# Transposing a layer's gathered rows one pass earlier, in a four-layer graph kernel

## What was changed

The gathers under the last dense pass go into a ring of 4 groups instead of into whole-length buffers. Two steps behind them, TensorE turns the own rows into one PSUM bank, ScalarE copies them to `own_t`, TensorE turns the other rows into the same bank, and VectorE copies them to `other_t`. The last number of each part is the place within a step of four node groups. GpSimd waits for both turns before it fills a ring slot again. `layer2_ends` reads `own_t` and `other_t` and no longer turns or copies. In `attention`, TensorE projects group k - 1 before it turns group k, and ScalarE's part `leaks` goes before `copies`.

```diff
-def ahead_stage(nc, semaphore, sh, t, o, own, other):
+def ahead_stage(nc, ctx, semaphore, c, sh, t, o, own_t, other_t):
...
+    own, other = (ctx.enter_context(nc.sbuf_tensor("ah_" + k, [128, 4, GT, 128], F32)) for k in ("own", "other"))
+    turned = ctx.enter_context(nc.psum_tensor("ah_turned", [128, 512], F32))
...
             if reused(g, 4):
                 pool.wait_ge(gathered[k], r * 32 * GT)
+                pool.wait_ge(own_turned, g - 3)
+                pool.wait_ge(other_turned, g - 3)
...
-                        out=to[:, at], out_offset=None, in_=t["x2"],
+                        out=to[:, k, j, :], out_offset=None, in_=t["x2"],
...
-        def finish():
-            for k in range(4):
-                pool.wait_ge(gathered[k], 32 * slot_tiles(sh, k, 4))
-        return [(0, gather, 0)], finish
-    return {"gpsimd": gpsimd}
+        return [(0, gather, 0)], None
+
+    def tensor(pe):
+        def turn_own(g, k, r, tiles):
+            pe.wait_ge(gathered[k], r * 32 * GT + 32 * tiles)
+            if reused(g, 1):
+                pe.wait_ge(other_out, g)
+            for j in range(tiles):
+                last = pe.transpose(turned[:, j * 128:(j + 1) * 128], own[:, k, j, :], c["ident"][:, :])
+            last.then_inc(own_turned, 1)
+
+        def turn_other(g, k, r, tiles):
+            pe.wait_ge(own_out, g + 1)
+            for j in range(tiles):
+                last = pe.transpose(turned[:, j * 128:(j + 1) * 128], other[:, k, j, :], c["ident"][:, :])
+            last.then_inc(other_turned, 1)
+        return [(2, turn_own, 0), (2, turn_other, 2)], None
+
+    def scalar(act):
+        def copy_own(g, k, r, tiles):
+            act.wait_ge(own_turned, g + 1)
+            act.activation(own_t[:, g * GE:g * GE + tiles * 128], turned[:, 0:tiles * 128], ACT.Copy).then_inc(own_out, 1)
+        return [(2, copy_own, 1)], None
+
+    def vector(dve):
+        def copy_other(g, k, r, tiles):
+            dve.wait_ge(other_turned, g + 1)
+            dve.tensor_copy(other_t[:, g * GE:g * GE + tiles * 128], turned[:, 0:tiles * 128]).then_inc(other_out, 1)
+        return [(2, copy_other, 3)], None
+    return {"gpsimd": gpsimd, "tensor": tensor, "scalar": scalar, "vector": vector}
...
# attention
-                edge_rings(pe, sh, (0, turn), (1, project))
+                edge_rings(pe, sh, (1, project), (0, turn))
...
-                edge_rings(act, sh, (0, copies), (1, leaks), (3, logs), (3, invert), (2, exps), (0, masks), (5, square))
+                edge_rings(act, sh, (1, leaks), (0, copies), (3, logs), (3, invert), (2, exps), (0, masks), (5, square))
...
# layer2_ends: xa_t, xb_t are now the whole own_t, other_t, read at g * GE
-                def turn(g, k, r, tiles):
...
-                edge_rings(pe, sh, (0, turn), (1, gaps), (2, edge), (3, combine), unrolled=True)
+                edge_rings(pe, sh, (0, gaps), (1, edge), (2, combine), unrolled=True)
...
-                    act.activation(xa_t[:, k, 0:n], turned_a[:, 0:n], ACT.Copy)
-                    act.activation(xb_t[:, k, 0:n], turned_b[:, 0:n], ACT.Copy).then_inc(x_t_out, 1)
...
-                           (0, copies), (1, absolute), (2, take), (7, scale2))
+                           (1, absolute), (2, take), (7, scale2))
```

More of the change, by code:

```diff
@@ L1329, in load_joined, with sem @@
         .then_inc(ready[k], 16)
-def ahead_stage(nc, semaphore, sh, t, o, own, other):
-    gathered, issuing = [semaphore(f"ah_gathered{k}") for k in range(4)], semaphore("ah_issuing")
+def ahead_stage(nc, ctx, semaphore, c, sh, t, o, own_t, other_t):
+    def sem(name):
+        return semaphore("ah_" + name)
+    own, other = (ctx.enter_context(nc.sbuf_tensor("ah_" + k, [128, 4, GT, 128], F32)) for k in ("own", "other"))
+    turned = ctx.enter_context(nc.psum_tensor("ah_turned", [128, 512], F32))
+    gathered = [sem(f"gathered{k}") for k in range(4)]
+    own_turned, own_out, other_turned, other_out, issuing = (
+        sem(k) for k in ("own_turned", "own_out", "other_turned", "other_out", "issuing"))
     def gpsimd(pool):
@@ L1341, in gather @@
                 pool.wait_ge(gathered[k], r * 32 * GT)
+                pool.wait_ge(own_turned, g - 3)
+                pool.wait_ge(other_turned, g - 3)
             pool.sem_inc(issuing, 1)
             for j in range(tiles):
-                at = slice((g * GT + j) * 128, (g * GT + j + 1) * 128)
                 for to, numbers in ((own, o["own_at"]), (other, o["other_at"])):
                     pool.indirect_dma_start(
-                        out=to[:, at], out_offset=None, in_=t["x2"],
+                        out=to[:, k, j, :], out_offset=None, in_=t["x2"],
                         in_offset=bass.IndirectOffsetOnAxis(ap=numbers[:, g * GT + j:g * GT + j + 1], axis=0),
                         bounds_check=last_node, oob_is_err=False).then_inc(gathered[k], 16)
-        def finish():
-            for k in range(4):
-                pool.wait_ge(gathered[k], 32 * slot_tiles(sh, k, 4))
-        return [(0, gather, 0)], finish
-    return {"gpsimd": gpsimd}
+        return [(0, gather, 0)], None
[24 more added lines that the diff above has]
+    return {"gpsimd": gpsimd, "tensor": tensor, "scalar": scalar, "vector": vector}
 def layer0_ends(nc, c, sh, t, w, o, gram_ends):
@@ L2035, in compose_stage, with layer2_ends @@
     return {"tensor": tensor, "scalar": scalar, "vector": vector}
-def layer2_ends(nc, c, sh, t, w, o, xa, xb):
+def layer2_ends(nc, c, sh, t, w, o, xa_t, xb_t):
     with stage(nc) as (ctx, semaphore):
@@ L2047, in layer2_ends @@
         joined, per_count = sb("joined", [128, 4, GE], BF16), sb("per_count", [128, 4, GE])
-        xa_t, xb_t = sb("xa_t", [128, 4, GE]), sb("xb_t", [128, 4, GE])
         gap, new_h, seg_sum = sb("gap", [128, 2, GE]), sb("new_h", [128, 2, GE]), sb("seg_sum", [128, 2, GE])
@@ L2052, in layer2_ends @@
         y, u2 = rows[:, :, :, 0:D], rows[:, :, :, D:2 * D]
-        turned_a, turned_b, gap_ps, own_ps, new_ps, lone_ps = (
+        gap_ps, own_ps, new_ps, lone_ps = (
             ctx.enter_context(nc.psum_tensor("e2_" + k, [128, 512], F32))
-            for k in ("turned_a", "turned_b", "gap_ps", "own_ps", "new_ps", "lone_ps"))
+            for k in ("gap_ps", "own_ps", "new_ps", "lone_ps"))
         out_ps = [ctx.enter_context(nc.psum_tensor(f"e2_out_ps{k}", [128, 512], F32)) for k in range(2)]
@@ L2060, in layer2_ends @@
             [sem(f"{name}{k}") for k in range(4)] for name in ("joined_in", "count_in", "scattered"))
-        (x_turned, x_t_out, gap_made, gap_out, new_made, new_out, own_made, seg_made, num_made, mean_made, out_made,
+        (gap_made, gap_out, new_made, new_out, own_made, seg_made, num_made, mean_made, out_made,
          y_made, u2_made, shift_made, y2_made, lone_made, issuing) = (sem(k) for k in (
-             "x_turned", "x_t_out", "gap_made", "gap_out", "new_made", "new_out", "own_made", "seg_made", "num_made",
+             "gap_made", "gap_out", "new_made", "new_out", "own_made", "seg_made", "num_made",
              "mean_made", "out_made", "y_made", "u2_made", "shift_made", "y2_made", "lone_made", "issuing"))
@@ L2103, in _, with columns @@
                     .then_inc(lone_made, 1)
-                def turn(g, k, r, tiles):
[L2106 to L2112, removed]
+                def columns(g, tiles):
+                    return slice(g * GE, g * GE + tiles * 128)
                 def gaps(g, k, r, tiles):
                     n = tiles * 128
-                    pe.wait_ge(x_t_out, g + 1)
                     if reused(g, 1):
                         pe.wait_ge(gap_out, g)
-                    pe.matmul(gap_ps[:, 0:n], w["w2n_t"][:, :], xa_t[:, k, 0:n], start=True, stop=False)
-                    pe.matmul(gap_ps[:, 0:n], w["w2n_neg"][:, :], xb_t[:, k, 0:n], start=False, stop=True) \
+                    pe.matmul(gap_ps[:, 0:n], w["w2n_t"][:, :], xa_t[:, columns(g, tiles)], start=True, stop=False)
+                    pe.matmul(gap_ps[:, 0:n], w["w2n_neg"][:, :], xb_t[:, columns(g, tiles)], start=False, stop=True) \
                         .then_inc(gap_made, 1)
@@ L2127, in edge @@
                         pe.wait_ge(new_out, g)
-                    pe.matmul(new_ps[:, 0:n], w["wne"][:, :], xb_t[:, k, 0:n], start=True, stop=False)
+                    pe.matmul(new_ps[:, 0:n], w["wne"][:, :], xb_t[:, columns(g, tiles)], start=True, stop=False)
                     pe.matmul(new_ps[:, 0:n], w["w2e_b"][:, :], gap[:, k % 2, 0:n], start=False, stop=True) \
@@ L2132, in edge @@
                         pe.wait_ge(num_made, g)
-                    pe.matmul(own_ps[:, 0:n], w["w2n_t"][:, :], xa_t[:, k, 0:n], start=True, stop=True) \
+                    pe.matmul(own_ps[:, 0:n], w["w2n_t"][:, :], xa_t[:, columns(g, tiles)], start=True, stop=True) \
                         .then_inc(own_made, 1)
@@ L2144, in combine @@
                         cols = slice(j * 128, (j + 1) * 128)
```

(8 more changed lines are left out.)

## The program it belongs to

```python
# layer 1 (attention, 8 heads of 16)
xp = x @ W
e  = leaky_relu(a_s[src] + a_d[dst], 0.2)            # and a self loop for each node
p  = exp(e - segment_max(e, dst)[dst])
h  = segment_sum(p / (segment_sum(p, dst)[dst] + 1e-16) * xp[src], dst) + bias
x  = layernorm(x + relu(batchnorm(h)) + x)
# layer 2
h      = x @ W_neigh.T + b_neigh
new_h  = concat([h[src], abs(h[dst] - h[src])]) @ W_edge.T + b_edge
s      = (h + segment_sum(new_h, dst)) / maximum(count, 1)
x      = layernorm(x + concat([x, s]) @ W_lin.T + b_lin)
```

## Where the time went without the edit

| what | value |
|---|---|
| time, median of 3 | 2331.14 us (2328.64 to 2332.2) |
| time of the profiled execution | 2331.58 us |
| span of the profiled execution | 2329.8 us |
| TensorE busy | 1320.5 us (57%) |
| VectorE busy | 1677.1 us (72%) |
| ScalarE busy | 1372.3 us (59%) |
| GpSimd busy | 1380.1 us (59%) |
| mean DMA rate | 159 GB/s |

### One profiled run, no edit

The page is one execution under the profiler, slowest core; times in us unless marked ns, Lnnn a source line. Parts: engine busy times, 40 slices in busy tenths (PEclk is TensorE's granted clock), DMA queues, the critical chain, the costliest instruction groups (busy, mean ns, idle before and its releaser), DMA issues. The chain is left out here.

```text
span 2329.8 us, 35085 instructions
## 1 busy us (share of the span) xinstructions
PE 1320.5 (57%) x7856; PEld 1039.9 (45%) x7984; DVE 1677.1 (72%) x6097; ACT 1372.3 (59%) x4540; POOL 1380.1 (59%) x1376
## 2 busy tenths in 40 slices
PE   0289999978836565537773116666499921322200
PEld 0188888868823222236663105556466511222200
DVE  7578787759919999979997536777769954777600
ACT  0089898865524555439995218999846632677400
POOL 2677777737767787300002767777306557777776
PEclk9999999989958889769996558998899965555555
DMA  7278877856663111017774318888723316665311
GB/s 249 98 199 239 237 231 232 241 171 181 191 182 88 43 43 43 23 62 246 245 244 137 98 58 262 290 293 292 234 77 117 105 64 166 182 184 140 84 45 37
DMA packets 343813, 370.10 MB, mean 159 GB/s; under 512 B 38032, under 2 KB 253140, under 8 KB 343265
## 3 DMA queue, kind: packets, MB, share of 16 engines
q1 hardware_dynamic: 301312, 281.74, 39.0%
q0 software_dynamic: 42336, 86.55, 13.1%
HBM read 194.65 MB, written 177.15 MB: 160 GB/s over the span
## 5 line engine op out<-in xcount | busy, mean ns | idle before, releaser
L1949 POOL DMA_INDIRECT x<-e_y,by_end_store_at x98 | 96.8, 987 | 329.9 <-DVE e_y L694 304.3
L1072 ACT ACTIVATE d_y<-d_u,d_shift,d_norm_inv 128x128 f32<-128x128 f32 x586 | 244.0, 479 | 0.0
L2092 POOL DMA_INDIRECT last<-e_rows,by_start_store_at x98 | 106.7, 1089 | 149.8 <-ACT e_rows L2180 115.7
L670 DVE BATCH_NORM_STATS2 d_norm_stats<-d_u 128x6 f32<-128x128 f32 (+1 forms) x782 | 170.6, 281 | 6.8
L1610 POOL DMA_INDIRECT at_xa<-x,by_end_own_at x98 | 130.3, 1329 | 40.7 <-issue 29.3
L1272 DVE TENSOR_SCALAR d_both<-d_summed,d_inv 128x128 f32<-128x128 f32 x391 | 110.1, 344 | 56.4 <-DMA last<-d_both 52.7
L1092 DVE SCALAR_TENSOR_TENSOR d_u<-d_summed,d_x 128x512 f32<-128x512 f32 x196 | 132.2, 674 | 22.9 <-PE d_summed L1038 15.2
L1058 ACT ACTIVATE d_x_t<-d_turned 128x512 f32<-128x512 f32 x196 | 114.1, 582 | 50.0 <-PE d_turned L1026 49.3
L684 ACT ACTIVATE e_norm_log<-e_norm_moments,ln_eps 128x4 f32<-128x4 f32 (+1 forms) x125 | 36.4, 291 | 174.1 <-DVE e_norm_moments L678 174.1
L2404 PE MATMUL e_turned<-ident,e_message 128*128 128x128 f32 x98 | 26.8, 428 | 195.9 <-DVE e_product L2475 179.2
L1417 POOL DMA_INDIRECT x<-e_y,by_end_store_at x98 | 97.5, 995 | 64.5 <-DVE e_y L694 34.2
(11 more groups left out here) (460 smaller groups left out, 5258.5 us busy)
## 6 DMA issues: line engine op xcount, KB each, us to landing
d_x<-x SPq DMA_DIRECT2D x291, 256.0 KB, 4.8
x<-d_y SPq DMA_DIRECT2D x194, 256.0 KB, 2.9
last<-d_both SPq DMA_DIRECT2D x58, 512.0 KB
last<-at_blank SPq DMA_DIRECT2D x39, 256.0 KB, 4.4
last<-d_both SPq DMA_DIRECT2D x39, 256.0 KB
h_h<-last SPq DMA_DIRECT2D x39, 256.0 KB, 4.8
last<-h_u SPq DMA_DIRECT2D x39, 256.0 KB
edge_table<-so_table SPq DMA_DIRECT2D x2, 3234.0 KB
```

The lines of the kernel that those rows point to most:

```text
L670: last = dve.bn_stats(nm["stats"][0:p, s, j, :], rows[:, j, :])
L1072: last = act.activation(y[0:p, s, j, 0:128], u[0:p, s, j, :], ACT.Identity, scale=norm["inv"][0:p, s, j:j + 1], bias=shift[0:p, s, j:j + 1])
L2092: pool.indirect_dma_start(out=t["last"], out_offset=bass.IndirectOffsetOnAxis(ap=o["store_at"][:, g * GT + j:g * GT + j + 1], axis=0), in_ ...
```

## On the chip

The kernel needs nearly the same time, 0.24% less.

The changed kernel takes 2323.9 us (median of 20 runs, 2318.78 to 2329.24); the kernel before, timed beside it, takes 2329.35 us (2324.08 to 2332.73). The ratio is 0.9976 with a 95% interval of 0.997 to 0.9983, so 5.6 us less (4.0 to 7.0). The profiled execution after took 2322.74 us, with a span of 2320.6 us; the one of before took 2331.58 us.

A forecast was written before the change was run, and what follows sets the result against it. The prediction took VectorE to bound attention, nearly full VectorE and TensorE layer 2's edge pass, and transfers the last dense pass, with ScalarE close behind. It summed 2331 - 5 - 8 + 5 = 2323 us, range 2310 to 2336 us.

The forecast's parts named there:

- three terms: Gains of 5 us in attention and 8 us in layer 2's edge pass, and a loss of 5 us in the last dense pass.
- Layer 2's edge pass, forecast at 8 us: Layer 2's edge pass: without turns and ScalarE copies, the start and the steady part together gain 8 us.
- The start: Start of layer 2's edge pass: it loses three turns and copies, some 4 us less.
- the steady part: Steady part of layer 2's edge pass: VectorE keeps all its work, so perhaps 4 us of its idle time is gained.
- The oversized term: Layer 2's edge pass, steady part: some of VectorE's 8% idle time is gained, perhaps 4 us.
- Attention, forecast at 5 us: Attention: the first half of VectorE's step runs one gather earlier, giving about 5 us once, not in each group.
- the step on what bounds it: Attention: VectorE's second half still needs ScalarE's exponentials, behind copies and next gather, so only about 5 us comes once.
- The last dense pass, forecast to lose 5 us: Last dense pass: transfers set the pace, ScalarE close behind gets 15.5 us of copies; about 5 us counted as lost.
- The rival: Last dense pass: ScalarE sets the pace, 15.5 us come back whole, kernel about 2337 us; slower by over 0.2%: chance 0.2.
- the other two terms: The forecast gains: 5 us in attention and 8 us in layer 2's edge pass.

## Afterwards

### Why the total came out near, though none of its three terms did

The forecast was 2323 us, 8 us less than before; the kernel takes 2323.9 us against 2329.35 us, ratio 0.9976 (0.997 to 0.9983), 5.6 us less. The main cause of the gain is that layer 2's edge pass no longer turns and copies rows: its length from TensorE's first turn or product to the last scatter is 214.6 us in the trace of the change and 214.2 to 216.8 us in four further executions that have the change there unaltered, against 220.0 and 221.1 us in the two that turn there. The mean difference is 5.3 us. With the turns alone and attention as it was, the kernel was 2.8 us faster (ratio 0.9988, 0.9979 to 0.9998); with the reordering in attention alone, the ratio was 0.9994 (0.9985 to 1.0004). Which of the two parts weighs more is thus seen in the stage lengths (5.3 against 2.4 us); the timed gains have the same order but overlapping intervals.

**Layer 2's edge pass, forecast at 8 us: right mechanism, over-sized.** The start was put at 4 us and the steady part at 4 us. The start gave 3.8 us in the mean (13.4 to 9.6 us before VectorE's first scan), the steady part 1.5 us (180.2 to 178.7 us). The oversized term is the idle share of VectorE, 8%, of which I took a quarter to come from TensorE; only a tenth did, and of the rest the trace names 5.3 us in which VectorE waits for its own statistics. With TensorE's transposes put back and nobody waiting for them, the steady part was 180.4 us again, so TensorE's time makes the whole gain of the steady part. The start is less clear. It moves by 2.6 us between executions of kernels with the change (8.5 to 11.1 us), in step with TensorE's granted clock (0.50, then 1.00; that is 1.2 and 2.4 GHz): it is 8.5 to 8.9 us where the clock rose 2.7 to 3.7 us after the first product, and 10.6 and 11.1 us where it rose after 7.9 and 8.9 us. Of the two executions that turn there, one started in 12.8 us with the clock rising after 6.4 us, the other in 14.0 us with the clock rising after 9.0 us. The latter is 2.9 us over the execution of the change with as late a rise (11.1 us), so in this one comparison at an equal clock 2.9 us belong to the turns and copies; how the gain divides among TensorE's time, the waits between turn and copy and the clock stays open.

**Attention, forecast at 5 us: the step on what bounds it failed.** I said that only the first half of VectorE's step could come earlier, since the exponentials stay behind the copies and the next gather. In fact VectorE got the whole 8.0 us at the start, in the second half too (its first sum came at 718.1 instead of 726.4 us), and then lost 6.1 of them: the last sum came 1.9 us earlier in the first pair of traces, and 2.4 us in the mean of five executions with the new order against two with the old. What the forecast missed is the new chain: with the projection first, TensorE's turn of the next group waits behind the value products, which wait for VectorE itself; ScalarE's copies, logarithm and inversion follow, and VectorE's division waits. At the lower clock the chain is 8.6 us against 7.8 us of other work, and in groups with more of the full clock it ends within 7.6 us, so about every third group loses 0.8 us. With logarithm and inversion moved ahead of the copies, the waits fell from 7.1 to 1.5 us, the last sum came 8.0 us earlier than before the change, and the kernel took 2319.81 us (ratio 0.9957, 0.9943 to 0.9971).

**The last dense pass, forecast to lose 5 us: it lost nothing.** That transfers set the pace was right; that ScalarE's 15.5 us would be partly paid was not. The new copies took 14.6 us of ScalarE and 16.7 us of VectorE, and the stage took 287.0 us in the mean of five executions (285.6 to 288.1), against 287.2 us in both executions without copies. The time came out of waits: VectorE's waits for stores fell from 52.7 to 37.1 us, ScalarE's for VectorE from 19.0 to 8.3 us, and the rate stayed at 285 GB/s. With the copies doubled the stage took 288.7 us with ScalarE busy 257.28 of 260 us, so after the change there was still room; the kernel's ratio was 0.9989 (0.9979 to 0.9999) then, so those further copies were perhaps not free. The shared PSUM bank does add waits to TensorE (32.0 and 10.6 us before the two turns), but TensorE's waits for ScalarE's copies fell by more, from 66.7 and 24.9 to 30.2 and 9.8 us. The rival, that ScalarE sets the pace and the kernel ends at 2337 us, is refuted by this.

The total was near by luck: the loss of 5 us that didn't come made up for 5 us too much in the other two terms. The stages sum to 7.7 us (2.4 and 5.3), and the timed difference is 5.6 us (4.0 to 7.0). The profiled executions differ by 8.8 us, so they are no fair sample of the medians; what the 2.1 us between 7.7 and 5.6 us are stays open. It is the same with the turns alone: layer 2's edge pass was 5.8 us shorter in their trace, and the timed difference was 2.8 us (0.5 to 4.9).

### What to carry to other kernels

An order change on an in-order engine moves every wait of the part that goes first ahead of the part that goes second: before it is made, follow the second part's consumers back to the engine that the first part waits for, and compare the loop with the work that engine has in hand, at the lower clock as well. An edge pass whose main engine is full gains from work taken off the others chiefly once, at its start, so count the serial instructions ahead of the full engine's first one. An engine that is 91% busy in a stage whose pace the stores set can still take work, up to the waits that it has there: compare the added time with those waits before counting it as a loss.

### What the runs showed of the hardware

- ScalarE at 257.28 of 260 us busy still let the stage run at 283 GB/s and end in 288.7 us, against 285 GB/s and 287.2 us with 235.93 us. I had expected a loss well before 99%.
- Idle transposes with no reader and no wait still cost VectorE's steady part 1.8 us, though TensorE (37.51 of 40 us) was less than full; VectorE's idle time before its scans grew from 4.9 to 6.6 us.
- The start of one and the same stage took 8.9 and 11.1 us in two executions of one kernel, with the granted clock at 1.00 and at 0.50 in its second 4 us. TensorE had waited 1.8 us for the stage's start in both. The Trainium skill, "Perfetto Trace Analysis", section "Tensor Engine Instruction (MATMUL, LD_WEIGHTS)", says that ends of TensorE's instructions in a profile are estimated, and that ScalarE and VectorE are strictly first in, first out. Because of the first, the lengths here are taken from starts of instructions and not from TensorE's ends. The second is borne out for ScalarE by attention, where ScalarE sat idle 6.87 us before the copy at 777.76 us, although the input of the logarithm behind it was there from 772.78 us on, when VectorE's `at_whole` ended.
